# Second half's first expert weights in sixteen 1 MB pieces; projection weights issued after the combination's rows

**Trace summary.** The page is one execution under the profiler, slowest core; times in us unless marked ns, Lnnn a source line. Parts: engine busy times, 40 slices in busy tenths (PEclk is TensorE's granted clock), DMA queues, the critical chain, the costliest instruction groups (busy, mean ns, idle before and its releaser), DMA issues.

```text
span 2788.1 us, 40544 instructions; the slowest of 8 cores (2622.9 to 2788.1 us)
## 1 busy us (share of the span) xinstructions
PE 2053.3 (74%) x14211; PEld 1292.2 (46%) x14358; DVE 996.2 (36%) x1931; ACT 670.6 (24%) x1278; POOL 775.7 (28%) x1050
## 2 busy tenths in 40 slices
PE   0326897975599701897999999975348999999950
PEld 0203443532244301786888888863214455554420
DVE  3641221211122144354555555542632222222215
ACT  3401111111011102453454555441401111111100
POOL 0052322322132234342343434321042111121104
PEclk9557999988799855998999999996559999999985
DMA  9596548589824195999878786601663315151539
GB/s 250 123 246 184 101 104 163 113 175 176 172 72 170 58 345 142 121 140 137 124 122 129 122 130 110 127 31 55 238 256 118 110 57 182 58 189 50 197 128 361
DMA packets 141793, 410.19 MB, mean 147 GB/s; under 512 B 54800, under 2 KB 54928, under 8 KB 135584
## 3 DMA queue, kind: packets, MB, share of 16 engines
q0 software_dynamic: 88832, 242.52, 43.6%
q1 hardware_dynamic: 52768, 165.08, 17.6%
HBM read 1364.09 MB, written 185.34 MB: 556 GB/s over the span
## 4 chain that ended last, share of the span: by engine, by line
PE 60%; DMA 17%; DVE 8%; issue 5%; ACT 4%; another core or an unknown queue 3%; POOL 1%; DVEq 0%; SPq 0%; ACTq 0%; POOLq 0%
PE pb L505 19%; PE pb L533 17%; PE pb L772 4%; PE pb L573 4%; DMA w1A<-ys_d,posu 4%; DMA res<-w2r,widp 3%; PE pb L791 2%; PE pbt L754 2%; DMA Crtile<-x_d 2%; DMA w1A<-w1bfd,widx 2%; PE pbt L519 2%; DMA w1A<-w1r,widp 2%; DMA res<-x 2%; DVE res L1272 1%
## 5 line engine op out<-in xcount | busy, mean ns | idle before, releaser
L505 PE MATMUL pb<-w1A,xall 128*128 128x512 bf16 x1612 | 381.1, 393 | 98.0 <-DMA w1A<-w1r,widp 55.4
L1300 DVE TENSOR_TENSOR xall<-pb,b1rep 128x512 bf16<-128x512 f32 x312 | 215.7, 692 | 518.5 <-PE pb L505 478.0
L533 PE MATMUL pb<-w2A,xall 128*128 128x512 bf16 x1628 | 374.0, 385 | 25.9 <-DMA w2A<-w2bfd,widx 13.8
L505 PEld LDWEIGHTS pb<-w1A,xall 128*128 128x128 bf16 x1664 | 165.1, 101 | 295.1 <-issue 122.9
L884 ACT COPY xall<-pb 128x512 f32<-128x512 f32 x78 | 45.6, 585 | 925.8 <-PE pb L533 730.6
L533 PEld LDWEIGHTS pb<-w2A,xall 128*128 128x128 bf16 x1664 | 162.5, 99 | 215.6 <-issue 36.1
L1289 DVE COPY xall<-pb 128x512 f32<-128x512 f32 x78 | 53.9, 691 | 566.3 <-PE pb L533 566.3
L890 ACT ACTIVATE xall<-pbt 128x1024 bf16<-128x1024 bf16 x156 | 151.4, 1021 | 365.8 <-PE pbt L519 365.8
L533 PE MATMUL pb<-res,xall 128*128 128x512 bf16 x816 | 190.0, 389 | 44.7 <-DMA res<-w2r,widp 43.5
L505 PE MATMUL pb<-res,xall 128*128 128x512 bf16 x806 | 185.3, 385 | 21.4 <-DMA res<-w1r,widp 20.0
L533 PEld LDWEIGHTS pb<-res,xall 128*128 128x128 bf16 x832 | 82.0, 100 | 141.6 <-issue 53.7
(11 more groups left out here) (294 smaller groups left out, 3515.8 us busy)
## 6 DMA issues: line engine op xcount, KB each, us to landing
ys_d<-xall SPq DMA_DIRECT2D x78, 512.0 KB
w1bfd<-w1r POOLq DMA_DIRECT2D x64, 512.0 KB, 8.5
w2bfd<-w2r POOLq DMA_DIRECT2D x64, 512.0 KB, 12.4
x_d<-res SPq DMA_DIRECT2D x48, 512.0 KB, 6.6
xall<-xs_d SPq DMA_DIRECT2D x78, 256.0 KB, 5.0
res<-x_d SPq DMA_DIRECT2D x4, 4096.0 KB, 15.0
xs_d<-w1A SPq DMA_DIRECT2D x1, 9984.0 KB, 69.6
res<-x SPq DMA_DIRECT2D x8, 1024.0 KB, 29.9
```

Source lines behind the costliest of these rows:

```text
L505: i = pe.matmul(pb[q][:, :], xT[k % 2][:, c * 128:(c + 1) * 128], w1[:, c * HF + 512 * q:c * HF + 512 * (q + 1)], start=(c == 0), stop=(c ...
L533: i = pe.matmul(pb[4 + m][:, :], hT[:, c * 128:(c + 1) * 128], w2[:, c * D + m * 512:c * D + (m + 1) * 512], start=(c == 0), stop=(c == 15))
L1300: v.tensor_tensor(hb[:, hs], pb[q][:, :], b1rep[half_of[k]][:, hs], ALU.add).then_inc(S["hb"], 1)
```

**Starting point.**

| | us |
|---|---|
| time, median of 3 runs (lowest to highest) | 2790.73 (2768.96 to 2791.17) |
| the profiled execution's own time | 2789.64 |
| its span, core 0 (the slowest) | 2788.1 |
| spans of the other cores | 2622.9 to 2692.8 |
| TensorE busy on core 0 | 2053.3 (74%) |
| GpSimd's DMA queue, share of 16 engines | 43.6% |
| chain of waits by engine | PE 60%, DMA 17%, DVE 8% |

**Task.**

```python
x = x + attn_a(layernorm(x))     # one head; softmax over the head axis
x = x + ffn(layernorm(x))        # g = 0
x = x + attn_b(layernorm(x))     # q, k, v projections, convolution, delta rule, EMA, output projection
x = x + ffn(layernorm(x))        # g = 1

def ffn(x):                      # 8 experts, 2 for each token
    topk_p, topk_i = top_k(softmax(x @ Wg), 2)
    # for each token and each of its experts e with probability p:
    #   y += p * (relu(x @ W1[e] + b1[e]) @ W2[e] + b2[e])   W1: 1024x2048, W2: 2048x1024
```

**Change tried.**

1. For g = 0, half 1's first weights come in 16 pieces of 1 MB (fp32 bytes) instead of 4 of 4 MB. Before, a 4 MB piece followed the W2 gather in lead tiles 1, 3, 5 and 7. Now lead tile 1 issues two small pieces between its W1 and W2 gathers and two after, and each of lead tiles 2 to 7 one between and one after. The wait for the spill stands ahead of lead tile 1's W2 gather now, for g = 1 as well, where the whole W1 load moves ahead of that gather too.
2. The four projection weight loads are issued after the combination's last row gathers instead of ahead of its first. TensorE's wait for them moves from the mixer's start to its first projection.

```diff
+        widl = sb("widl", (128, 8), U32)
+        w1l = w1r_d.rearrange("r (i d) -> (r i) d", i=8)
+        w2l = w2r_d.rearrange("r (i d) -> (r i) d", i=8)
...
+                if g == 0:
+                    for m in range(8):
+                        i = v.tensor_scalar(widl[:, m:m + 1], wf[:, NA:NA + 1], 8.0, float(m), ALU.mult, ALU.add)
+                    i.then_inc(S["rwl"], 1)
...
+                def small_piece(m):
+
+                    pool.indirect_dma_start(
+                        out=(w1S, w2S)[m // 8][1][:, 2048 * (m % 8):2048 * (m % 8 + 1)], out_offset=None,
+                        in_=(w1l, w2l)[m // 8],
+                        in_offset=IndirectOffsetOnAxis(ap=widl[:, m % 8:m % 8 + 1], axis=0),
+                        bounds_check=bc_l, oob_is_err=False).then_inc(S[f"gw{m // 8 + 1}1"], 16)
...
                         weights(0, after[k])
+                    if k == 1:
+
+                        pool.wait_ge(S["spl"], 256 * (g + 1))
+                        if g == 0:
+                            pool.wait_ge(S["rwl"], 1)
+                            small_piece(0)
+                            small_piece(1)
+                        else:
+                            whole(0, LEAD)
+                        bias(LEAD)
+                    elif g == 0 and k < LEAD and k > 0:
+                        small_piece(2 * k)
                     if k >= 1 and after[k - 1] is not None:
                         pool.wait_ge(S["ymm"], n)
                         weights(1, after[k - 1])
-                    if 1 <= k < LEAD:
-
-                        if k == 1:
-                            pool.wait_ge(S["spl"], 256 * (g + 1))
-                        if g == 0:
-                            if k % 2 == 1:
-                                m = k // 2
-                                piece(m // WP, LEAD, m % WP)
-                        elif k in (1, 4):
-                            whole(k // 4, LEAD)
-                        if k == 1:
-                            bias(LEAD)
+                    if g == 0 and k == 1:
+                        small_piece(2)
+                        small_piece(3)
+                    elif g == 0 and k < LEAD and k > 0:
+                        small_piece(2 * k + 1)
+                    elif g == 1 and k == 4:
+                        whole(1, LEAD)
...
-                if g == 0:
-                    pool.wait_ge(S["ymm"], NTI)
-                    pool.wait_ge(S["cwc"], 128)
-                    for i, wt in enumerate((wq_s, wk_s, wv_s, wo_s)):
-                        pool.dma_start(out=wt.rearrange("p (c d) -> p c d", c=8),
-                                       in_=wc_d[D * i:D * (i + 1), :].rearrange("(c p) d -> p c d", p=128)
-                                       ).then_inc(S["cw"], 16)
                 for t in range(NT):
                     if t >= 4:
                         pool.wait_ge(S["cmb"], NT * g + t - 3)
...
                 if g == 0:
+                    pool.wait_ge(S["ymm"], NTI)
+                    pool.wait_ge(S["cwc"], 128)
+                    for i, wt in enumerate((wq_s, wk_s, wv_s, wo_s)):
+                        pool.dma_start(out=wt.rearrange("p (c d) -> p c d", c=8),
+                                       in_=wc_d[D * i:D * (i + 1), :].rearrange("(c p) d -> p c d", p=128)
+                                       ).then_inc(S["cw"], 16)
                     barrier(pool, 1)
```

More of the change, by code:

```diff
@@ L166, in loads @@
         def loads(g, k):
-            n = NA + 1 if half_of[k] == 0 else NTI - NA
-            m = place[k] + (2 if half_of[k] == 0 else 1)
-            return 16 * WP * m if g == 0 else 16 * (WP * n + m)
+            if half_of[k] == 0:
+                m = place[k] + 2
+                return 16 * WP * m if g == 0 else 16 * (WP * (NA + 1) + m)
+            return 16 * (8 + WP * place[k]) if g == 0 else 16 * (8 + WP * (NTI - NA - 1) + place[k] + 1)
         def biases(g, k):
@@ L303, in build_nc @@
             "wc1", "wc2", "ldg", "ldk", "gst", "gsd", "grs", "gxl", "gtp", "gev0", "gev1", "glm", "vlg", "voh", "vmm", "vix",
-            "rz", "rexp", "rmask", "rmm", "rte", "rpos", "rcw", "rct", "rce", "b2m", "b2a", "spl", "xsc",
+            "rz", "rexp", "rmask", "rmm", "rte", "rwl", "rpos", "rcw", "rct", "rce", "b2m", "b2a", "spl", "xsc",
             "gw10", "gw11", "gw20", "gw21", "gb0", "gb1", "xld0", "xld1", "xld2", "xld3", "xld4", "xld5", "xtp", "xte",
@@ L765, in fill @@
                     if half == 0:
+                        if n == 0:
+                            pe.wait_ge(S["cw"], 64)
                         if p == 0:
@@ L813, in _ @@
             pe.wait_ge(S["cld3"], 48)
-            pe.wait_ge(S["cw"], 64)
             for i in ITERS:
@@ L1534, in _ @@
             pool.reg_mov(bc_p, 1024 * WP - 1)
+            bc_l = nc.gpsimd.alloc_register("bcl")
+            pool.reg_mov(bc_l, 8191)
             bc_w = nc.gpsimd.alloc_register("bcw")
```

**Predicted.** GpSimd's DMA queue was taken to bound core 0 where the change acts, by order rather than load. Gains of 18 us (lead) and 25 us (combination) sum to 43: 2790.7 - 43 = 2748 us, range 2720 to 2778.

**Outcome.** Faster: a run takes 0.65% less time than it did.

Over 20 runs of each kernel the median is 2764.71 us with the change and 2788.68 us without it. The ratio, which leaves out two runs of each kernel in a slower state of the chip (2811 us or more), is 0.9935, with a 95% interval of 0.9911 to 0.9959: some 18 us faster (11 to 25), where 43 us had been forecast. The time lies inside the stated range of 2720 to 2778 us, but only because that range reached down to a gain of 13 us. The profiled execution takes 2762.52 us with a span of 2760.9 us; core 0 is still the slowest, the others take 2661.5 to 2701.2 us. The two profiled executions are 27 us apart and the medians of all runs 24; one execution says little about some 18 us, since the runs of the kernel before that the ratio counts alone spread from 2768.96 to 2803.48 us.

The account below looks back on a forecast made before the run.

Parts of the forecast that it names:

- The first two terms: FFN's lead tiles: 18 us gained from fewer W1 gather waits; combination of g = 0: 30.2 us less wait for first rows.
- The third: After the combination's rows: the moved weight loads slow last stores and mixer's constants, charged 5 us, leaving a 25 us gain.
- The first rows' wait falls from 37.47 us to the 7.24 us of the second FFN, 30.2 us.: Head of the g = 0 combination: without weight loads ahead, its first rows wait as in g = 1; 30.2 us leave the path.
- I charge 5 us for slower stores and constants.: Behind the combination's rows: weights run beside last stores, mixer's constants and first row loads; DMA engines later almost idle; 5 us.
- 22.2 of the 30.1 us of lead waits can be removed, and only tile 1 goes on waiting, about 4 us.: Lead stretch, TensorE's W1 gather waits: 1 MB pieces take 4 to 5 us, covered by the second layer; gain 18 us.
- The rival: Lead gathers stall 14 x 3 = 42 us, weights hold barrier and mixer's small loads 30 us: about 2811 us; no separate chance.
- the order change in the second FFN: Lead of g = 1: the changed order moves a wait from one gather to the next and should cost nothing.

**Why the prediction was only partly right.**

The direction was right and the size was not: 43 us were forecast and about 18 measured (ratio 0.9935, 0.9911 to 0.9959). The forecast was 18 us in the FFN's lead tiles plus 30 us at the combination, less 5 us for what the moved loads slow down. The first two terms were much too large: the lead tiles kept about 3 us of the 18, and the combination ended 20 us sooner instead of 30. The third was about right on core 0 (4 us), and half of what was paid as a mean over the cores (10 us).

**The main cause of the measured gain** is the second part. With the four projection weights (8 MB) behind the combination's rows, the mixer's first projection starts 131.6 us after the FFN's last matmul instead of 142.2, as a mean over the cores: 10.6 us, and it is sooner on each of the 8. With this part alone the stage is the same, 131.5 us, and the time 0.9968 of before (0.9936 to 1.0001). On core 0, which sets the time, the stage took 144.9 and 143.5 us in the two kernels with the loads ahead of the rows and 132.9 and 129.2 us in the two with them behind: 13 us. The small pieces in the lead tiles add about 3 us by the length of the first FFN, a size that the times of that part alone (0.9988, 0.9957 to 1.0018) can't tell from nothing. So the stage accounts for some 13 of the 18 us, inside the ratio's interval of 11 to 25 us; where the rest comes from, if there is a rest, is not shown.

**"The first rows' wait falls from 37.47 us to the 7.24 us of the second FFN, 30.2 us."** This step failed by taking the wait at the head of the combination for what the whole stage would lose. The head did move: on core 0 the first addition came 43.2 us after the FFN's last matmul before and 13.5 us after it with the change, 29.7 us sooner. But the last addition came only 19.7 us sooner (82.5 us instead of 102.2), because the rows behind the first now took 69.0 us instead of 59.0. The second FFN is no measure of the first one without weights: with the weights left out altogether, last matmul to last addition still took 82.6 us on core 0, against 69.8 us in the second FFN of the kernel before. As means over the cores it was 102.8 us before, 80.2 us with no weights and 82.1 us with the change, so 22.6 us could be had there and the change got 20.7.

What makes the first FFN's rows slower on core 0 is, as far as the traces show, the neighbour. In the kernel without weights core 0 gathered its rows at 334 GB/s while core 1 moved 329, and at 401 once core 1 was down to 149, with its DMA engines full each time. In the kernel before, core 0 got its rows so late that core 1 was nearly done (core 0 moved 399 to 419 GB/s from 1010 us on); started 30 us sooner, they meet core 1's. In the second FFN core 0 is alone, because it finishes last. In the run without weights core 1 was still gathering through more than half of that stretch: core 0 moved 293 to 358 GB/s beside it and 419 GB/s when it had finished, and the stage took 76.5 us instead of 69.8. No run was built to take core 1's traffic away. The Trainium skill, in "DMA: Bandwidth & Descriptors", section "Bandwidth", says that with both cores of an HBM domain streaming each gets roughly half of the domain's bandwidth (about 358 GB/s), and gives 425 GB/s for one alone. The rates here agree in kind, with 329 to 334 GB/s each and 401 to 419 alone or nearly so; with both streaming they lie below the page's figure.

**"I charge 5 us for slower stores and constants."** As a mean over the cores they cost 10: the last addition to the first projection took 39.4 us before and 49.6 us after. On core 0 it took 42.7 us before and 46.7 us after, so there the 5 us were about right. One line of idle DMA engines at 1080 us had been taken as room, but the loads start before that, beside the last stores and the constants that the barrier and the mixer wait for: these and the first row load sum on core 0 to 14.7 us before and to 19.9 us with the weights' part alone. With the loads issued only once the constants had landed, the stage fell from 49.6 to 43.3 us on the mean: the price is the sharing.

**"22.2 of the 30.1 us of lead waits can be removed, and only tile 1 goes on waiting, about 4 us."** Two things failed here. The 30.1 us were the highest of 24 readings of the lead with 4 MB pieces (8 cores in each of three kernels: 15.0 to 30.1 us, mean 22.3). Of that mean about 9 us are the first wait, ahead of any piece. And a 1 MB piece, put at 4 to 5 us and taken to be covered by the second layer, was neither: now issued ahead of the W2 gathers, it holds up the second layer itself, by steps of 6.34 and 7.23 us on core 0's chain behind one piece and of 13.91 us behind lead tile 1's two, of which TensorE stood idle 8.8 us. The lead waits were 15.8 us on the mean of the three kernels with small pieces. So 6.5 us less was waited, not 18, and about 3 of them were left at the FFN's end.

The rival, pieces that stall every gather by 3 us and weights that hold the barrier for their whole length, did not come: the waits are 3 or 4 in the lead on core 0, not 14, and the weights' payback was 10 us on the mean, not 30. That the order change in the second FFN costs nothing holds on core 0, where that FFN takes 645.2 and 647.7 us with the old order and 643.8 to 647.6 us with the new one. As a mean over the cores it became 3 us longer (622.9 to about 625.9 us), as much as the small pieces had gained in the first FFN.

**What to carry to other kernels.**

What a transfer costs on the path is not the difference between two waits in two stretches, and a wait at the head of a stage is not the stage: rows that start 30 us sooner on core 0 ended 20 us sooner. To price a transfer, leave the transfer out in the same stretch, or correct for what else moves there, the neighbour core included. Moving a load out of the way of one critical transfer pays only if nothing critical stands at its new place; the last stores ahead of a barrier and the first loads behind it are critical too, and waiting for the constants to land got another 8 us out of the same stage (131.6 to 123.4 us as a mean over the cores). Waits behind a shared queue vary from core to core and run to run, so read them on all cores before they are summed: one core's 30.1 us stood for a mean of 22.3.

**What the runs showed of the hardware.**

- A DMA share of 1.0 is not one rate: gathering the same kind of rows with full engines in the kernel without weights, core 0 moved 334 GB/s at 970 to 980 us, while core 1 moved 329, and 401 GB/s at 1000 to 1010 us, while core 1 moved 149; in that run's second FFN 293 GB/s beside core 1's 345, and 419 beside 56.
- Gathers in which every row is out of bounds still wait their turn in GpSimd's queue: three of them waited 9.4 to 16.4 us on the chain behind 4 MB pieces, and behind two 1 MB pieces one waited 13.91 us.
- Two queues share the engines without order of need: 512 KB of a last store took 2.60 and 4.55 us in two kernels with no weights beside it, and 6.83 and 7.80 us in the two with 8 MB of weights in the other queue.
